# The causal mask of the one-expert maximum tiles: a mask matmul on TensorE, or an add fused with the maximum on VectorE

### What does this kernel compute?

```python
q = jnp.einsum('bnsd,neod->bneso', sx, wq)
k = jnp.einsum('bnsd,nod->bnso', sx, wk)
v = jnp.einsum('bnsd,nod->bnso', sx, wv)
causal = jnp.where(jnp.tril(jnp.ones((s, s), bool)), 0.0, -jnp.inf).astype(x.dtype)
scores = jnp.einsum('bnesd,bntd->bnest', q, k) * d ** 0.5 + causal
att = jax.nn.softmax(scores, axis=-1)
qkv = jnp.einsum('bnest,bntd->bnesd', att, v)
```

### What was edited?

For a tile of one expert, no mask matmul is issued; VectorE instead adds a row mask and takes the maximum in one operation, which also writes the masked scores to a tile `masked` that nobody reads. The row mask `maskrow` is built once: 512 columns in bfloat16, of which the last `w` are used for a tile of `w` keys. Tiles of two and four experts stay as they were. Each fused operation has an idle increment of a semaphore (`held`) ahead of it. VectorE's start had 34 such increments; now there are 108, in the first pass, at slot 15 of head 1.

```diff
-FETCH_PAD = 34
+FETCH_PAD, PAD_AT = 108, (1, 15)
...
+        maskrow = sb("maskrow", [P, S], BF16)
+        masked = sb("masked", [P, MX_BANKS, S], BF16)
...
+            pool.memset(maskrow[:], 0.0)
...
+            pool.affine_select(out=maskrow[:], in_=maskrow[:], compare_op=ALU.is_ge, fill=BIG, base=S - P,
+                               pattern=[[-1, S]], channel_multiplier=1)
...
                     for i in range(ne):
-                        nc.tensor.matmul(MX[:, mx_bank(n, pos), i * w:i * w + w], QT[0:96, n, e0 + i, P * c:P * c + P],
-                                         KT[0:96, n, 0:w], start=(i == 0), stop=False)
-
+                        mm = nc.tensor.matmul(MX[:, mx_bank(n, pos), i * w:i * w + w], QT[0:96, n, e0 + i, P * c:P * c + P],
+                                              KT[0:96, n, 0:w], start=(i == 0), stop=(ne == 1))
+                    if ne == 1:
+                        mm.then_inc(mx_full, 1)
+                        return
                     diag = MX[:, mx_bank(n, pos), 0:ne * w].rearrange("p (e s) -> p e s", e=ne)[:, :, P * c:w]
                     nc.tensor.matmul(diag, identb[:], maskneg[:, 0:ne, :], start=False, stop=True).then_inc(mx_full, 1)
...
-            for _ in range(FETCH_PAD):
-                held(dve)
-
...
+                    if ne == 1:
+                        held(dve)
+                        nc.vector.tensor_tensor_reduce(out=masked[:, mx_bank(n, pos), 0:w], in0=MX[:, mx_bank(n, pos), 0:w], in1=maskrow[:, S - w:S],
+                                                       scale=1.0, scalar=BIG, op0=ALU.add, op1=ALU.max,
+                                                       accum_out=mx[:, n % 2, e0, c:c + 1]).then_inc(mx_free, 1)
+                        return
                     tile = MX[:, mx_bank(n, pos), 0:ne * w].rearrange("p (e t) -> p e t", e=ne)
                     nc.vector.tensor_reduce(mx[:, n % 2, e0:e0 + ne, c], tile, AX.X, ALU.max).then_inc(mx_free, 1)
...
+                        if ph is PHASES[0] and at == PAD_AT:
+                            for _ in range(FETCH_PAD):
+                                held(dve)
```

### Where does the old version spend its time?

The page is one execution under the profiler, slowest core; times in us unless marked ns, Lnnn a source line. Parts: engine busy times, 40 slices in busy tenths (PEclk is TensorE's granted clock), DMA queues, the critical chain, the costliest instruction groups (busy, mean ns, idle before and its releaser), DMA issues. The chain is left out here.

```text
span 1236.0 us, 30632 instructions
## 1 busy us (share of the span) xinstructions
PE 1112.2 (90%) x9518; PEld 648.5 (52%) x9584; DVE 899.8 (73%) x2013; ACT 672.0 (54%) x1458; POOL 608.5 (49%) x541
## 2 busy tenths in 40 slices
PE   3689999999999999999999999999999999998722
PEld 2346465555656555555655555565655555554312
DVE  3466666777778778777778877777877878777575
ACT  2345665655656565655656665565656565554411
POOL 2012252556574555556554555657455555647411
PEclk9789999999999999999999999999999999999955
DMA  3252433332413433342332423341343332220000
GB/s 110 81 137 72 114 83 106 81 108 78 115 47 82 116 85 95 85 109 65 95 86 79 113 78 106 77 115 46 82 116 85 95 86 68 80 76 23 1 17 17
DMA packets 81894, 102.37 MB, mean 83 GB/s; under 512 B 11700, under 2 KB 61364, under 8 KB 81844
## 3 DMA queue, kind: packets, MB, share of 16 engines
q1 hardware_dynamic: 81844, 101.72, 30.1%
HBM read 63.41 MB, written 23.07 MB: 70 GB/s over the span
## 5 line engine op out<-in xcount | busy, mean ns | idle before, releaser
L1059 DVE TENSOR_REDUCE mx<-MX 128x1 f32<-128x384 f32 (+3 forms) x704 | 425.8, 636 | 78.9 <-PE MX L700 62.4
L904 ACT ACTIVATE PT<-ST 128x512 f32<-128x512 f32 (+1 forms) x704 | 361.9, 558 | 121.4 <-PE ST L714 120.0
L567 POOL TENSOR_TENSOR psum<-PT 128x768 f32<-128x768 f32 x128 | 232.9, 1841 | 54.6 <-ACT PT L904 44.2
L696 PE MATMUL MX<-KT,QT 96*128 96x384 f16 (+3 forms) x1024 | 237.5, 302 | 11.2 <-DVE mx L1059 6.5
L711 PE MATMUL ST<-QT,KT 98*128 98x512 f16 (+1 forms) x704 | 237.5, 363 | 3.6 <-ACT PT L904 1.1
L629 POOL TENSOR_TENSOR trs<-tvs,mhalf 128x16 f32<-128x16 f32 x30 | 87.1, 2905 | 280.5 <-DVE tvs L1203 280.5
L726 PE MATMUL O<-PT,V 128*32 128x512 f32 (+3 forms) x2048 | 177.8, 442 | 0.9 <-ACT PT L904 0.9
L700 PE MATMUL MX<-maskneg,identb 128*128 128x128 bf16 x702 | 171.7, 245 | 0.0
L696 PEld LDWEIGHTS MX<-KT,QT 96*128 96x128 f16 x1024 | 89.7, 98 | 124.6 <-DVE mx L1059 38.1
L714 PE MATMUL ST<-masknegT,identb 128*128 128x128 bf16 (+1 forms) x640 | 147.6, 231 | 0.0
L711 PEld LDWEIGHTS ST<-QT,KT 98*128 98x128 f16 x704 | 68.7, 98 | 80.8 <-issue 28.6
(11 more groups left out here) (181 smaller groups left out, 1686.3 us busy)
## 6 DMA issues: line engine op xcount, KB each, us to landing
QT<-q_scratch SPq DMA_DIRECT2D x128, 256.0 KB, 4.1
adj_i<-adj SPq DMA_DIRECT2D x16, 1024.0 KB, 7.4
q_scratch<-qhi SPq DMA_DIRECT2D x64, 128.0 KB
q_scratch<-qlo SPq DMA_DIRECT2D x64, 128.0 KB
mrep<-nonzero_scratch SPq DMA_DIRECT2D x64, 128.0 KB
xin<-x SPq DMA_DIRECT2D x16, 256.0 KB, 4.4
x2ring<-x SPq DMA_DIRECT2D x16, 256.0 KB, 4.5
KT<-khi SPq DMA_DIRECT2D x128, 32.0 KB, 3.3
```

The source lines that it names most:

```text
L567: pool.tensor_tensor(psum[:, e0:e0 + ne], first, second, ALU.add).then_inc(added, 1)
L696: nc.tensor.matmul(MX[:, mx_bank(n, pos), i * w:i * w + w], QT[0:96, n, e0 + i, P * c:P * c + P], KT[0:96, n, 0:w], start=(i == 0), stop=F ...
L904: nc.scalar.activation(PT[:, n % 2, a:a + ne * w], ST[:, (11 * n + c) % 2, 0:ne * w], ACT.Exp, scale=SCALE).then_inc(exp_done, 1)
L1059: nc.vector.tensor_reduce(mx[:, n % 2, e0:e0 + ne, c], tile, AX.X, ALU.max).then_inc(mx_free, 1)
```

### How long did it take before?

| | |
|---|---|
| time, median of 3 | 1240.39 us (1237.93 to 1240.71) |
| the profiled execution | 1237.9 us, span 1236.0 us |
| TensorE (PE) busy | 1112.2 us, 90% |
| VectorE (DVE) busy | 899.8 us, 73% |
| ScalarE (ACT) busy | 672.0 us, 54% |
| GpSimd (POOL) busy | 608.5 us, 49% |
| mean granted TensorE clock | 0.965 of full speed |

### Faster or slower?

Run time stayed within half a per cent, up by 0.23%.

The changed kernel takes 1243.68 us (median of 20 runs, 1239.44 to 1244.58) against 1240.38 us before (median of 20, 1237.86 to 1243.34): a ratio of 1.0023, 95% interval 1.0015 to 1.0031. It is 3.3 us slower; 1219 us had been forecast.

What follows compares the result with a forecast made beforehand. TensorE was taken to bound the steady part, busy 264.07 of 273 us. Removed mask matmuls save 31 us, a third of it lost in waits for banks: 1240 - 21 = 1219 us, range 1203 to 1240.

Steps and rivals of the forecast that it cites:

- TensorE bounds the steady part, so each mask matmul taken out comes off in full: TensorE's stream, steady part: 512 mask matmuls removed at 0.06 us each save 31 us, as long as VectorE keeps up.
- The fused operation costs at most 0.1 us: VectorE's add-and-maximum with its idle increment: some 0.1 us more each at most, 51 us in all, fitting VectorE's free time.
- a third of the gain is lost in later banks: Maximum tiles' three banks: held longer and freed later, so a third of the 31 us is lost in waits.
- The strongest way to the other side: VectorE's fused maxima: 0.3 us more each, 154 us in all, making VectorE the bound; about 1270 us; slower given 0.13.
- The padding of 108 idle increments at the start costs nothing: VectorE's start: 108 increments take at most about 3 us, within a stretch where VectorE sits idle for 10.90 us.

### Why was the prediction wrong?

**The outcome and its main cause.** The change was forecast to take 1240 us to 1219: 31 us saved by the mask matmuls, and a third of that lost to VectorE. It took the kernel to 1243.7. Both terms were off. Removing the mask matmuls alone, with plain maxima on VectorE, took the kernel to 1225.4 us, so the saving is 15.3 us; VectorE's half of the change then takes 18.3 us back (1243.7 - 1225.4; with the masks kept it cost 13.2). The largest single piece of that, and the one that turns a gain into a loss, is a collision: the whole change with one more wait, so that GpSimd's `fx` (an add in the tail of an earlier item) can't meet VectorE's x2 (the graph layer's output added to the input), took 1234.2 us. So 9.5 us are lost because x2, an operation with two inputs in SBUF, comes 0.06 us behind `fx` in 11 items and takes 1.76 us instead of 0.68, where before it came 0.11 us ahead and was left alone. It ended 0.55 us after `fx`, most of the 0.68 us that it takes alone. VectorE's next maxima come later for it, and TensorE waits for them: its idle time ahead of the scores for the maxima is 24.3 us in the change and 14.0 with the added wait.

What moved x2 are about 0.17 us between the scaling ahead of it and the first maximum: 0.80 us before, 0.97 with the fused operation and its increment. A plain maximum with the same increment takes 0.92, so the increment makes most of it.

The Trainium skill, "SBUF — State Buffer", section "Who interferes with whom", says that a VectorE instruction with two SBUF inputs contends with a GpSimd instruction that reads SBUF, that the pair of ports which the two share is an exclusive lock, and that issue order decides who blocks. The times of x2 and `fx` before, after and with the added wait agree with that. Two other runs agree only if the recorded starts are not the order of issue: with plain maxima behind increments `fx` is recorded 0.01 us ahead of x2, and with a memset put ahead of x2 in the kernel before, 0.16 us ahead, and x2 was held in neither (0.68 and 0.63 us).

**TensorE bounds the steady part, so each mask matmul taken out comes off in full.** The first step that failed, and by its size the larger: 31 us were forecast and 15.3 came. That TensorE was busy for 264 of 273 us was read as a stream without slack. The price of a mask matmul was right (0.23 to 0.18 us between starts). But with the masks out and nothing changed on VectorE, an item fell by 1.16 us, from 70.63 to 69.47, not by the 1.9 us of 32 matmuls at 0.06. By the start times of one item, the gaps that held a mask shrank by 1.88 us in all, and eleven other gaps grew by 0.72 us, the three largest ahead of scores for a maximum and of a `nat_w` product: a part of what is saved turns into waiting. TensorE's busy time covers matmuls that overlap, so it doesn't show such slack.

**The fused operation costs at most 0.1 us, and a third of the gain is lost in later banks.** The second step that failed: some 10 us were forecast and 18.3 were lost. The operation itself is as cheap as hoped: 685 ns as before, and from a fused maximum to the next operation it is 0.61 us (610.23 to 610.84), where two plain ones lie 0.60 to 0.61 apart. Only behind VectorE's own last result it starts about 0.16 us later than a plain one, more than the 0.1 us. Banks do come free later, but not by the length of an operation, which is what the prediction weighed: 9.5 us hang on the instant at which VectorE arrives at an operation that GpSimd can hold up. A sum of durations can't show that; the two neighbouring starts in the timeline of before, 608.26 for x2 and 608.37 for `fx`, could have.

**The strongest way to the other side** was put as a fused operation 0.3 us slower, ending at 1270 us. The end was slower, but by another way: that operation is not slower at all.

**The padding of 108 idle increments at the start costs nothing.** The effect was right, the price wrong. The forecast took at most 3 us for 108, from 34 that seemed to fit into 0.97 us. The trace of the kernel before has those 34 from 0.88 to 3.96 us, most of them beside VectorE's first memset (1.30 to 3.07). In the changed kernel the 108 run from 27.23 to 37.63 us, 10.4 us or 0.097 each, and 204 of them in the same place held VectorE for 19.67 us. So the 108 fit into the gap of 10.9 us with half a microsecond to spare.

**What stays open.** The change with the added wait is still 8.9 us slower than the masks out with plain maxima (1234.2 against 1225.4), or 0.75 us an item (70.22 against 69.47). In TensorE's idle time it shows ahead of the `nat_w` products (17.8 us with the masks out alone, 24.0 with the change and the wait) and of the scores for the maxima (9.8 and 14.0). What makes VectorE late there is in part argued: the traces show two things, neither taken out by a run. A fused maximum behind VectorE's own last result starts about 0.16 us later than a plain one, and plain maxima with the same increments made an item 0.16 us longer. And `zr`, another operation with two SBUF inputs, comes earlier against GpSimd's sum `psum` and takes 0.97 us instead of 0.65:

With the masks out and plain maxima, GpSimd and VectorE in the timeline:

```profile
759.34 3.58 POOL L567 TENSOR_TENSOR psum<-PT 128x768 f32<-128x768 f32 x2
...
762.66 0.65 DVE L1168 TENSOR_TENSOR zr<-nat,rL 128x256 f32<-128x256 f32 x1 [0.19 <-ACT nat L938]
```

With the whole change and the added wait:

```profile
767.89 3.58 POOL L569 TENSOR_TENSOR psum<-PT 128x768 f32<-128x768 f32 x2
...
770.88 0.97 DVE L1178 TENSOR_TENSOR zr<-nat,rL 128x256 f32<-128x256 f32 x1
```

In both, `zr` ends about 0.38 us after the sums do (762.92 and 771.47), however early it starts. The fused maximum without an increment, with its wait on itself, wasn't tried; nor was `zr` kept away from the sums, nor the added wait put into the kernel before. There a later `fx` seems to cost nothing: with a memset ahead of x2 it took 1.93 us in place of 1.72, and an item stayed at 70.64 us.

### What carries over to other kernels?

Before work is moved to VectorE, look in the timeline for its operations with two inputs in SBUF that start within a few tenths of a microsecond of a GpSimd operation: a small shift there can cost most of GpSimd's instruction in each pass, as here 1.08 us beside one of 1.28. If such an order is good by luck, make it certain by a wait on the engine that has slack; here one wait on GpSimd was worth 9.5 us. A busy share of 97% on TensorE is no proof that each matmul taken out is paid in full: here half was.

### What did the runs show of the hardware that was not expected?

- The fused operation with an accumulator is two instructions, but the read of 83 ns overlaps with the next operation: back to back it costs 0.61 us against 0.60 for the plain maximum.
- An idle increment takes 0.096 to 0.097 us in a row of 204 or of 108. Ahead of a maximum it is nearly free while VectorE has work queued (0.60 us from one maximum to the next with an increment between them, as without), and sets it back by about 0.12 us when VectorE has run dry (from `txs` to a plain maximum 0.80 us without it, 0.92 with it; to the fused one 0.97).
- Which of x2 and `fx` is held turns within a few hundredths of a microsecond, and not by the recorded starts alone. With `fx` recorded 0.06 us ahead, x2 took 1.76 us; with `fx` 0.01 us ahead, x2 took 0.68 and `fx` 1.83; with a memset of VectorE 0.02 us ahead of `fx`, x2 passed as well, although it started 0.16 us behind `fx`. Whether the memset held the path, or the recorded start of `fx` lies ahead of its first read, wasn't settled.
